# Early-fusion block on eight cores: removal of filler products, a new projection order, a copy moved to VectorE, a last pair on three engines, gate roots scaled by GpSimd

### Which function is being tuned?

```
h = attention(patch_embed(x))                       # 64 tokens x 192 per image, 12 heads of 16
h = concat([h, txt])                                # 96 tokens per image, 2 images per core
xi, res = split(layernorm(h) @ W_in)                # 384 channels each
u  = silu(causal_conv4(xi)); dbl = u @ W_x          # delta (rank 48), B (16), C (16)
delta = softplus(dbl[:48] @ W_dt + b_dt)
dA_cum = exp(reverse cumsum of shifted delta*A)     # 16 states
y  = sum_n C_n * cumsum(delta*u*B_n*dA_cum) / (dA_cum + 1e-12) + u*D
h  = h + (y * silu(res)) @ W_out
h  = h + bitlinear(silu(gate) * up)                 # gate, up = bitlinear(layernorm(h)); int8 tokens, ternary weights
```

### What does the change do?

- The filler products between patch tiles go; those ahead of the projections fall from 4 to 2. The constants that the first stages need are loaded on their own after the second patch tile, the others after w_q.
- k and q are projected in turn by half (k0, q0, k1, q1).
- On ScalarE the last copy of the turned probabilities comes ahead of the first weight sum, and the copy aoT0 ahead of the second. VectorE's text statistics move behind the attention.
- The rounding of f_out is cut in two halves; the scalings of the gain rows by ScalarE go, and GpSimd multiplies each gate root by the same factor.
- duT is copied by VectorE ahead of the first inputs, instead of by ScalarE between decays(0) and guards(0).
- Last pair: VectorE scans two thirds, guards the first third straight from PSUM, and GpSimd multiplies that third by C; TensorE adds the second third first.

```diff
-WARM_BEFORE = (0, 0, 2, 1, 0, 0)
...
@@ sync
                 load("patches%d" % k, patch_sb[:, k], patches[k])
-            load("const", const_sb[:, 128:208], consts[:, 128:208])
+                if k == 1:
+                    load("const96", const_sb[0:F, 128:142], consts[0:F, 128:142])
             load("w_k", wk_sb, w_qk[:, 1])
             load("w_q", wq_sb, w_qk[:, 0])
+            load("const", v128, consts[:, 142:208])
@@ gpsimd
+            def scaled_root(name, count, dst, src):
+                pool.wait_ge(sem(name + "_asked"), count)
+                link(P.tensor_tensor(dst, src, minus_half[:, :], ALU.pow))
+                P.tensor_scalar(dst, dst, UP, None, ALU.mult).then_inc(sem(name), 1)
...
             times_c(6)
+            pool.wait_ge(sem("guarded"), PAIRS)
+            third = out_ring[:, (PAIRS - 1) % RING, 0].rearrange("p b s l -> p (b s l)")
+            P.tensor_tensor(third, third, c_rows[:, PAIRS - 1, :], ALU.mult).then_inc(sem("c_pool"), 1)
             for i in range(2):
-                root("root_in", i + 1, st[:, i, RMS_IN:RMS_IN + 1], st[:, i, ARG_IN:ARG_IN + 1])
+                scaled_root("root_in", i + 1, st[:, i, RMS_IN:RMS_IN + 1], st[:, i, ARG_IN:ARG_IN + 1])
...
-                root("root_out", i + 1, st[:, i, RMS_OUT:RMS_OUT + 1], st[:, i, ARG_OUT:ARG_OUT + 1])
+                scaled_root("root_out", i + 1, st[:, i, RMS_OUT:RMS_OUT + 1], st[:, i, ARG_OUT:ARG_OUT + 1])
@@ tensor
             for k in range(KT):
-                keep_warm(WARM_BEFORE[k], bank(7))
                 pe.wait_ge(sem("ld_patches%d" % k), 16)
...
-            keep_warm(4, bank(7))
+            keep_warm(2, bank(7))
             pe.wait_ge(sem("tT_ready"), 2)
             pe.wait_ge(sem("ld_w_k"), 16)
             project(wk_sb, 0, k_ps, "k_ps")
-            project(wk_sb, 1, k_ps, "k_ps")
             pe.wait_ge(sem("ld_w_q"), 16)
             project(wq_sb, 0, q_ps, "q_ps")
+            project(wk_sb, 1, k_ps, "k_ps")
             project(wq_sb, 1, q_ps, "q_ps")
...
-            keep_warm(2, bank(0))
-            pe.wait_ge(sem("xnT_text"), 1)
+            keep_warm(1, bank(0))
             turn(0)
...
                 if p < PAIRS - 1:
                     pe.wait_ge(sem("c_pool"), p + 1)
-                for m in range(CT):
+                for m in range(CT) if p < PAIRS - 1 else (1, 0, 2):
                     if p == PAIRS - 2:
                         pe.wait_ge(sem("c_pool"), p + 1 + m)
-                    if p == PAIRS - 1:
-                        pe.wait_ge(sem("last_guarded"), m + 1)
+                    if p == PAIRS - 1 and m == 0:
+                        pe.wait_ge(sem("c_pool"), p + CT)
+                    if p == PAIRS - 1 and m > 0:
+                        pe.wait_ge(sem("last_guarded"), m)
@@ scalar
+            act.wait_ge(sem("a_log_ready"), 1)
+            A.activation(Aneg[:, :, :], Aneg[:, :, :], ACT.Exp).then_inc(sem("exp_A"), 1)
+            act.wait_ge(sem("pT_ps"), 2)
+            A.activation(pT[:, 1, 2], pT_ps[1][2], ACT.Copy).then_inc(sem("pT_last"), 1)
             act.wait_ge(sem("pool_set"), 1)
             abs_sums(0)
-            act.wait_ge(sem("pT_ps"), 2)
-            A.activation(pT[:, 1, 2], pT_ps[1][2], ACT.Copy).then_inc(sem("pT_last"), 1)
-            abs_sums(1)
             act.wait_ge(sem("aoT_ps"), 1)
             A.activation(aoT[:, 0, :], aoT_ps[0], ACT.Identity, bias=bv96[:, 0:1]).then_inc(sem("aoT_ready0"), 1)
+            abs_sums(1)
             abs_sums(2)
...
-            A.activation(f_out_tmp[:, :], f_out_raw[:, :], ACT.Copy, scale=wscale[:, 1:2], bias=MAGIC).then_inc(sem("f_out_rounded"), 1)
+            round_f_out(0)
...
-            act.wait_ge(sem("ld_rows"), 48)
-            A.activation(g_half[:, :], g_half[:, :], ACT.Copy, scale=UP).then_inc(sem("gains_up"), 1)
+            round_f_out(1)
...
             decays(0)
-            act.wait_ge(sem("duT_ps"), 1)
-            A.activation(duT[:, :, :], duT_ps, ACT.Copy).then_inc(sem("duT_ready"), 1)
             guards(0)
             for p in range(1, PAIRS):
                 decays(p)
                 guards(p)
-            act.wait_ge(sem("ld_rows"), 48)
-            A.activation(rows_bc[:, :], rows_bc[:, :], ACT.Copy, scale=UP).then_inc(sem("gains_up"), 1)
@@ vector
-            dve.wait_ge(sem("ld_txt"), 16)
-            measure(1, h[0:NX, 1, :])
...
+            dve.wait_ge(sem("ld_txt"), 16)
+            text_stats = mark(V.bn_stats(stats[0:NX, 1, :], h[0:NX, 1, :]))
             dve.wait_ge(sem("aoT_ps"), 2)
             V.tensor_scalar(aoT[:, 1, :], aoT_ps[1], bv96[:, 1:2], None, ALU.add).then_inc(sem("aoT_ready1"), 1)
+            marked(text_stats)
+            aggregated(1)
...
+            def guard_first_third():
+                marked(last_scans[0])
+                dve.wait_ge(sem("last_guards"), 1)
+                dve.wait_ge(sem("y_acc"), last - RING + 1)
+                V.scalar_tensor_tensor(last_out[:, 0].rearrange("p b s l -> p (b s l)"), last_guard[:, 0].rearrange("p b s l -> p (b s l)"),
+                                       1.0, state_ps[last][:, 0:2 * T], ALU.add, ALU.mult).then_inc(sem("guarded"), 1)
...
+            dve.wait_ge(sem("duT_ps"), 1)
+            V.tensor_copy(duT[:, :, :], duT_ps).then_inc(sem("duT_ready"), 1)
             first_inputs()
             for p in range(PAIRS - 1):
                 scan(p)
                 guard_state(p)
-            last_scans = [scan_last(m) for m in range(CT)]
-            last_c = [guard_last_c(0), guard_last_c(1)]
-            guard_last(0)
-            last_c.append(guard_last_c(2))
+            last_scans = [scan_last(0), scan_last(1)]
+            guard_first_third()
+            last_c = {1: guard_last_c(1)}
             guard_last(1)
+            last_scans.append(scan_last(2))
+            last_c[2] = guard_last_c(2)
             guard_last(2)
```

More of the change, by code:

```diff
@@ L165, in early_fusion @@
         wo_ps = bank(6)[:, 0:D]
-        xnT_ps = [[bank(3 if m == 0 else 7)[0:F, 0:NI] for m in range(2)],
+        xnT_ps = [[bank(3 if m == 0 else 6)[0:F, 0:NI] for m in range(2)],
                   [bank(7)[0:F, NX * m:NX * (m + 1)] for m in range(2)]]
@@ L348, in _ @@
             times_c(6)
+            pool.wait_ge(sem("guarded"), PAIRS)
+            third = out_ring[:, (PAIRS - 1) % RING, 0].rearrange("p b s l -> p (b s l)")
+            P.tensor_tensor(third, third, c_rows[:, PAIRS - 1, :], ALU.mult).then_inc(sem("c_pool"), 1)
             for i in range(2):
-                root("root_in", i + 1, st[:, i, RMS_IN:RMS_IN + 1], st[:, i, ARG_IN:ARG_IN + 1])
-            pool.wait_ge(sem("gains_up"), 2)
+                scaled_root("root_in", i + 1, st[:, i, RMS_IN:RMS_IN + 1], st[:, i, ARG_IN:ARG_IN + 1])
+            pool.wait_ge(sem("ld_rows"), 48)
             pool.wait_ge(sem("yf_ready0"), 1)
@@ L460, in _ @@
             pe.wait_ge(sem("xnT_image"), 2)
+            pe.wait_ge(sem("xnT_text"), 1)
             cols = xnT[:, :, :, :].rearrange("p m b l -> p m (b l)")
@@ L476, in _ @@
                 mm(dt_ps[m], w_dt_sb[:, 128 * m:128 * (m + 1)], xdbc[0:RANK + 1, :], True, True).then_inc(sem("dt_ps"), 1)
[L477 to L480, removed]
+            for b in range(NB):
+                ins = pe.transpose(bT_ps[:, b, :], xdbc[64:F, L * b:L * (b + 1)], ident[64:F, 64:F])
+            ins.then_inc(sem("bT_ps"), 1)
             def spread_b():
@@ L549, in _ @@
             stay_warm(3)
+            pe.wait_ge(sem("duT_ready"), 1)
+            stay_warm(3)
             pe.wait_ge(sem("in_ready"), 1)
@@ L552, in _ @@
             pe.wait_ge(sem("guard_ready"), 1)
-            stay_warm(4)
+            stay_warm(2)
+            pe.wait_ge(sem("decay_ready"), 2)
+            stay_warm(3)
             pe.wait_ge(sem("scanned"), 1)
             stay_warm(3)
-            pe.wait_ge(sem("duT_ready"), 1)
             for p in range(PAIRS - 1):
@@ L647, in _ @@
             A = nc.scalar
-            act.wait_ge(sem("a_log_ready"), 1)
-            A.activation(Aneg[:, :, :], Aneg[:, :, :], ACT.Exp).then_inc(sem("exp_A"), 1)
+            act.wait_ge(sem("ld_const96"), 16)
             act.wait_ge(sem("t_ps"), 1)
@@ L692, in _, with round_f_out @@
                          ).then_inc(sem("xnT_image"), 1)
-            act.wait_ge(sem("wscale_ready"), 1)
-            A.activation(f_out_tmp[:, :], f_out_raw[:, :], ACT.Copy, scale=wscale[:, 1:2], bias=MAGIC).then_inc(sem("f_out_rounded"), 1)
+            def round_f_out(half):
+                c = slice(2 * D * half, 2 * D * (half + 1))
+                act.wait_ge(sem("wscale_ready"), 1)
+                A.activation(f_out_tmp[:, c], f_out_raw[:, c], ACT.Copy, scale=wscale[:, 1:2], bias=MAGIC).then_inc(sem("f_out_rounded"), 1)
+            round_f_out(0)
             def first_tap(j):
@@ L739, in _ @@
             abs_delta(0)
+            abs_delta(1)
             exp_delta(0)
-            abs_delta(1)
             abs_delta(2)
@@ L802, in _ @@
```

(29 more changed lines are left out.)

### What did one profiled run look like?

The page is one execution under the profiler, slowest core; times in us unless marked ns, Lnnn a source line. Parts: engine busy times, 40 slices in busy tenths (PEclk is TensorE's granted clock), DMA queues, the critical chain, the costliest instruction groups (busy, mean ns, idle before and its releaser), DMA issues.

```text
span 88.5 us, 1599 instructions; the slowest of 8 cores (87.7 to 88.5 us)
## 1 busy us (share of the span) xinstructions
PE 78.8 (89%) x552; PEld 70.4 (80%) x552; DVE 66.9 (76%) x136; ACT 63.9 (72%) x160; POOL 39.1 (44%) x50
## 2 busy tenths in 40 slices
PE   5999999799999997986999999499999799979960
PEld 5999957587998784974989998499999589857930
DVE  0000589646189589999999999999999977999980
ACT  5002037792787899999999999999999999266030
POOL 6100600205020041997979898987939200413300
PEclk9999999999999999999999999999999999999999
DMA  1899989996000001666930000000000000000002
GB/s 30 186 247 246 217 222 232 232 239 204 12 0 0 8 10 42 120 164 82 349 136 0 7 0 0 0 0 0 4 0 0 0 0 7 0 0 0 0 0 67
DMA packets 3677, 6.78 MB, mean 77 GB/s; under 512 B 644, under 2 KB 2742, under 8 KB 3574
## 3 DMA queue, kind: packets, MB, share of 16 engines
q1 hardware_dynamic: 3670, 6.69, 30.5%
HBM read 6.52 MB, written 0.16 MB: 76 GB/s over the span
## 4 chain that ended last, share of the span: by engine, by line
ACT 38%; PE 19%; DVE 16%; DMA 10%; SPq 7%; issue 6%; POOL 1%; DVEq 0%; ACTq 0%
PE PS L361 14%; ACT guard_ring L782 13%; ACT decay_ring L768 12%; DMA raw_or_gate<-in_f_in_dram 10%; SPq L199 7%; ACT PS L768 5%; DVE PS L1053 3%; PE PS L538 3%; DVE u_pre L944 3%; DVE PS L1064 2%; DVE guard_ring L1072 2%; ACT L748 1%; ACT tmp_or_up L663 1%; ACT abs_dt L733 1%; ACT exp_dt L737 1%
## 5 line engine op out<-in xcount | busy, mean ns | idle before, releaser
L538 PE MATMUL PS<-out_ring,eighth 128*128 128x192 f32 x96 | 17.8, 331 | 1.9 <-POOL out_ring L319 1.4
L361 PE MATMUL PS<-ones 128*128 128x128 f32 x118 | 18.5, 303 | 1.0 <-DVE ones L870 1.0
L538 PEld LDWEIGHTS PS<-out_ring,eighth 128*128 128x128 f32 x96 | 15.3, 190 | 3.3 <-issue 1.6
L361 PEld LDWEIGHTS PS<-ones 128*128 128x128 f32 x118 | 16.6, 212 | 1.7 <-DVE ones L870 1.0
L782 ACT ACTIVATE guard_ring<-later,Ahalf 128x192 f32<-128x192 f32 x48 | 17.3, 441 | 0.0
L319 POOL TENSOR_TENSOR out_ring<-out_ring,c_rows 128x1152 f32<-128x1152 f32 x6 | 15.8, 2628 | 3.1 <-DVE out_ring L1086 3.1
L1053 DVE TENSOR_TENSOR_SCAN PS<-decay_ring,PS 128x1152 f32<-128x1152 f32 x5 | 12.8, 2559 | 0.3 <-ACT decay_ring L768 0.2
L768 ACT ACTIVATE decay_ring<-delta_pad,Aneg 128x190 f32<-128x190 f32 x36 | 13.0, 441 | 0.0
L361 PE MATMUL PS<-patch_sb,duT 96*128 96x192 f32 (+2 forms) x80 | 11.9, 301 | 0.7 <-DVE out_ring L1086 0.7
L361 PEld LDWEIGHTS PS<-patch_sb,duT 96*128 96x128 f32 x80 | 11.6, 191 | 0.9 <-issue 0.9
L1086 DVE SCALAR_TENSOR_TENSOR out_ring<-guard_ring,PS 128x1152 f32<-128x1152 f32 x7 | 9.5, 1354 | 0.7
(11 more groups left out here) (172 smaller groups left out, 139.7 us busy)
## 6 DMA issues: line engine op xcount, KB each, us to landing
patch_sb<-in_patches_dram SPq DMA_DIRECT2D x6, 160.0 KB, 3.9
raw_or_gate<-in_f_in_dram SPq DMA_DIRECT2D x1, 768.0 KB, 8.7
c_rows<-c_by_pair SPq DMA_DIRECT2D x1, 768.0 KB, 9.8
w_in_sb<-in_w_in_dram SPq DMA_DIRECT2D x1, 576.0 KB, 12.1
w_mix_sb<-in_w_mix_dram SPq DMA_DIRECT2D x1, 432.0 KB
f_out_raw<-in_f_out_dram SPq DMA_DIRECT2D x1, 384.0 KB, 10.0
b_rows<-b_by_pair SPq DMA_DIRECT2D x2, 192.0 KB, 5.7
c_rows<-c_by_pair SPq DMA_DIRECT2D x2, 192.0 KB, 4.9
```

Source lines behind the costliest of these rows:

```text
L361: return pe.matmul(o_, l_, r_, start=start, stop=stop)
L538: ins = pe.matmul(y_ps[m], eighth[:, :], out_ring[:, p % RING, m, :, s, :], start=False, stop=(p, s) == (PAIRS - 1, 1), skip_group_check=True)
```

### How fast was the old version?

| what | value |
|---|---|
| time of the profiled execution / its span on the slowest core | 90.3 us / 88.5 us |
| busy: TensorE / VectorE / ScalarE / GpSimd | 78.8 / 66.9 / 63.9 / 39.1 us |
| VectorE scan of one pair (L1053), mean | 2.56 us |
| VectorE guard of one pair (L1086), mean | 1.35 us |
| VectorE copy out of PSUM (L909), 128x384 and 128x256 | 0.54 and 0.41 us |
| last pair on VectorE: scans 3 times 128x384 (L1064), C products (L1072), guard products (L1078) | 2.64 in all, 1.43 for two and 0.55 for the third, 0.54 and 1.00 for two |
| last of TensorE's products for the last pair (L538) ends | 73.08 us |
| GpSimd root of 128x1 (L262), mean / a 128x1 scaling on GpSimd (L290) | 0.554 / 0.34 us |
| GpSimd product of 128x384 with C (L317), three | 2.93 us |

### What was expected?

Three stages bound the kernel in turn: a front chain through TensorE, VectorE and ScalarE, then a middle turning VectorE-bound. Terms -1.3 + 0.4 - 0.75 + 0.15 = -1.5 us, from 90.3 to 91.1, gave 89.3 us, range 88.0 to 90.5.

### Did it help?

Change in run time: +0.81%.

The changed kernel is slower: 1.0081 of the time before (95% interval 1.0051 to 1.0111), about 0.7 us, where 1.5 us less was forecast. Times here compare undisturbed executions, so the plain medians (94.43 and 91.52 us), which hold disturbed ones too, are not used. The profiled execution took 91.87 us with a span of 90.1 us, against 90.3 and 88.5 us before.

What follows compares the result with a forecast made beforehand.

Steps and rivals of the forecast that it cites:

- the front: Start through attention to aoT0: fewer fillers, k0 then q0, and pT copied before the weight sum bring it 1.3 us earlier.
- the middle: Scans of the pairs: duT copy on VectorE delays the first scan 0.95 us; the stage turns VectorE-bound, giving back 0.4 us.
- the last pair: Last pair: VectorE loses a product pass and gating need no longer wait for TensorE; 0.75 us gained.
- the tail: Gate roots: each 0.4 us longer on GpSimd; VectorE has slack at three of four, so 0.15 us is lost.
- one load issue of 0.43 us: Front: the projections' gain is capped by the landing of the patches and by one more load issue, 0.43 us.
- k0 and q0 in turn: Front: k0 then q0 feeds ScalarE a projection pair earlier, but VectorE's two kbd products bound what follows.
- 3.94 us each: Middle: VectorE needs 2.56 + 1.35 us per pair, about 3.94 us with gaps.
- one product pass of VectorE, 0.5 us: Last pair: VectorE loses a product pass of about 0.5 us, part of the 0.75 us gain.
- The other half of the term: Last pair: gating need no longer wait for TensorE; guard products ended at 71.92, TensorE at 73.08; part of 0.75 us.

### Why was the prediction wrong?

The prediction summed the front at -1.3 us, the middle at +0.4, the last pair at -0.75 and the tail at +0.15, and came to 1.5 us less. The kernel became 0.8% slower (ratio 1.0081, 1.0051 to 1.0111). Two costs that no term of the sum held are the main cause: a table load of ScalarE that the change put on the path of the front, 1.0 us in the traces, and an instruction fetch of VectorE that the change pushed into the last store, 0.68 us. The last pair, which won 0.16 us and not 0.75, comes next.

**Front, -1.3 us: wrong, +0.5 us.** The prediction reckoned reorderings and filler products and took ScalarE as ready when the patches are. Before the change ScalarE's first instruction was the exponential of A, behind a single wait; the automatic table load stood ahead of that wait and ran at 0.72 us, in idle time. The change moved the exponential back, so the first instruction became the copy tT, behind two waits. One of the two, that for the patch products, came to stand on the table load itself. The load of 1.28 us then ran at 9.41 instead of 0.72 us. Timelines of core 3, before:

```profile
0.72 1.28 ACT L650 ACT_TABLE_LOAD   x1 [0.72 <-PEq L1367]
```

and after:

```profile
9.41 1.28 ACT L664 ACT_TABLE_LOAD   x1 [9.41 <-PE PS L371]
...
10.71 0.36 ACT L664 ACTIVATE tT<-PS,const_sb 96x128 f32<-96x128 f32 x1
```

That the second wait is what moved the load is read from these two kernels; no run tested it alone. With one line that loads the table first, the projections started 0.53 instead of 1.58 us after the last patch product, and the kernel took 1.004 of the kernel before (1.0009 to 1.0071). So the traces show the whole microsecond; the timings show about half of it. The Trainium skill gives about 1283 ns for a table load (ScalarE: Activation LUTs, "What ACT_TABLE_LOAD costs"), which agrees with 1.28 us here; the drain of some 1380 ns that it adds for a switch of sets is not seen at this first load, as the copy starts 0.02 us behind it. It names the back end as what places the loads (ScalarE activation tables: per-element evaluation and per-set limits, "Table sets in the compiler and the runtime").

The second miss in the front is the landing of the patches. The filler products were not what held the last patch product: its end moved from 8.66 to 9.09 us (median of the cores), with TensorE waiting up to 1.0 us for the last tile. The prediction capped its gain by one load issue of 0.43 us and still booked one. With the small load of 96 rows put behind the patches, the product ended at 8.46 us instead of 9.22, and the kernel took 1.000 instead of 1.004, with overlapping intervals. Over all traces the medians are 9.09, 9.22 and 9.11 us with that load among the patches, 8.46, 8.58 and 8.85 us with it behind them, and 8.66 and 8.78 us with the constants loaded as before the change. The medians speak against the load among the patches, but the cores of one execution scatter by 0.5 to 1.3 us, so the size of its cost isn't settled.

What the prediction said of the rest of the front held: k0 and q0 in turn gave little, since VectorE's two kbd products bind (scores start 1.92 us after the projections, before 2.02). From the projections' start to the input projection the stream is 0.6 us shorter on five cores and 0.9 us on three; the moved copies on ScalarE are the likely source, with pT no longer behind the weight sum, but no run takes them one by one.

**Middle, +0.4 us: right in its mechanism, half in size.** The copy of duT on VectorE took 0.93 us, as estimated, and VectorE then set the pace. The first scan came 0.85 us later relative to du, not 0.95, and the next six pairs took 23.56 us, not the 23.64 of the prediction's 3.94 us each; so at the seventh scan 0.20 us was left.

**Last pair, -0.75 us: mis-sized, -0.16 us.** From its first scan to the first output statistics it takes 7.98 us instead of 8.14; with the old order put back, 8.14 again. The prediction counted one product pass of VectorE, 0.5 us, as removed and left the price of the others as it was. The next C product ran beside GpSimd's and took 1.34 us instead of 0.54, and GpSimd's own third took 1.32 instead of 0.98; that ate more than the removed pass, and VectorE's part of the last pair became 0.18 us longer. The other half of the term held: the gating waited less for TensorE and won 0.34 us, which leaves 0.16. The trace before the change held the sign: of VectorE's two C products listed together with 1.43 us, the first, started while GpSimd was still multiplying, took 0.94 us and the second 0.54 (core 3). The Trainium skill calls the port pair that VectorE and GpSimd share an exclusive lock, held for a whole instruction (SBUF — State Buffer, "Who interferes with whom"); a VectorE instruction with two inputs in SBUF takes part, and the long product is one. By this the wait should be up to one instruction of the other, and 1.34 - 0.54 = 0.80 us lies within GpSimd's 0.98 us for a third. The GpSimd product that was running ended at 69.9 us and VectorE's at 70.3, which agrees roughly.

**Tail, +0.15 us: right.** From the first statistics to the last write of h it is 12.05 us instead of 11.88. Three of four roots had slack; the fourth held the text tile's quantisation.

**The end of the kernel: no term, +0.68 us.** With VectorE's 188 instructions before the change, its last instruction fetch, a packet of 8 KB, came 1.1 to 1.5 us after the end. With two instructions more it came 1.15 to 1.42 us after the last write of h and stood among the packets of the last store. One of the store's 16 completions arrived at 2.46 to 2.81 us after that write instead of within 2.0 us, and the end waits for all of them: the last write of h to the end took 3.06 us instead of 2.38. Two empty fills on an idle VectorE, added to the kernel before, did the same: 3.10 us and a time of 1.0103 (1.0029 to 1.0178), to which 0.22 us in the middle, where a VectorE instruction started late, also added. Taking two instructions off VectorE, on top of an early table load and the small load behind the patches, brought 2.39 us back and the time to 0.9891 (0.9848 to 0.9934), from 1.000. The Trainium skill describes a sequencer that fetches its instructions over a DMA queue of its own in blocks of 16 KiB, the cost "mostly hidden" (Runtime: NRT & Kernel Launch, "Instruction fetch mechanics"). The trace agrees on the queue; the packet is 8 KB here, and its cost is not hidden, since it falls on the store that the end waits for.

So the ideas of the change were worth 1.1%, 1.0 us, once these losses were gone, less than the 1.5 us forecast. The greatest part of what is missing is the last pair, 0.6 us short. The front won 0.85 us in that trace and not 1.3: its start can't come before the last patch lands, and on some cores f_in and f_out land late: there TensorE waited 0.3 to 1.1 us for the weight sums, and a faster front stops there.

### What carries over to other kernels?

When a change alters which instruction comes first on ScalarE, look where the table load goes and what it waits for; loading the table by an explicit first line cost nothing here, as ScalarE was idle at 0.72 us. When work moves from one engine to a second while the second is busy, look for what the first runs beside it. When TensorE runs fillers between loads, ask for the landing of the last load before booking their time as gain. And when a time moves by 1% with no stage to show for it, compare the instruction queue's packets with the last store: adding or removing two idle instructions tells whether they collide, but measure the rest of the stream too, as two instructions can move more than one fetch.

### What did the runs show of the hardware?

- A fetch of 8 KB, 0.3 to 0.8 us long, that falls into a store of 48 KB holds back one of the store's 16 completions: the other 15 came within 2.03 us of the last write, the last at 2.46 to 2.93 us, on all eight cores in each of four kernels. The end came 0.6 to 0.7 us later in the median.
- With 188 VectorE instructions this fetch fell behind the end, with 190 into the store, and with 192 it started 0.2 to 0.4 us after the last write, before the packets of the last store, and all 16 completions came within 2.01 us. In that kernel the last write itself came 0.36 us late. The packet starts only after that write, so the write didn't wait for it to land; what held it stays open. The late VectorE instruction of the kernel with two fills, 0.2 us late and 0.8 to 1.0 us ahead of a fetch, may be of the same kind.
- A load of 96 rows of 56 bytes, 5 KB in all, put between 160 KB tiles, went with a last patch product that ended 0.2 to 0.8 us later (three traces against three); the scatter between cores is as large.
- The same C product on VectorE took 0.54 us alone and 1.34 us beside GpSimd's products.
